# The first two blocks of a feed-forward, attention, feed-forward kernel: both k products ahead of r and v

### Which function is being tuned?

```python
def ffn(x):                       # x already layer-normalized
    x_prev = concatenate([zeros, x[:, :-1, :]], axis=1)
    xr = mu_r * x + (1.0 - mu_r) * x_prev
    xk = mu_k * x + (1.0 - mu_k) * x_prev
    r = sigmoid(xr @ W_r.T)
    k = square(relu(xk @ W_k.T))
    return r * (k @ W_v.T)

x = x + 0.5 * ffn(layernorm(x))
x = x + attention(layernorm(x))   # causal, one head of width 1024
x = x + 0.5 * ffn(layernorm(x))
```

### Which lines change?

Block 0 and block 1 get a common start. TensorE now computes the k product of block 0, with the transposes of tiles 4 to 7 between its parts, then the k product of block 1, then r and v of block 0, each tile by tile, and then r and v of block 1. Block 1 gets an xnf buffer and an xk buffer of its own, block 0 a relu buffer of its own; the bank plan of the first two blocks follows the new order. ScalarE copies the transposes of tiles 4 to 6 out of PSUM, and VectorE that of tile 7. VectorE takes the statistics of tiles 4 to 7 between the four pairs of chunks that it mixes for block 0, mixes xk of block 1 ahead of both xr, and takes the statistics of tiles 8 to 11 ahead of the first gates; ScalarE takes the four sigmoids of block 0 ahead of the normalizations of tiles 8 to 11. The loads of x tiles 4 to 7 are issued with the first four and no longer wait for the k weights; the first k weight chunk is issued one tile earlier, and the v weights are issued in pairs after the reciprocal deviations of tiles 4 to 7. Transposes of later key tiles wait for the buffers that now lie in their place.

```diff
     late = [4, 5, 6, 7, 0, 1, 2, 3]
-    for m in range(4):
-        put(("T", m), m)
+    for m, b in enumerate((6, 7, 2, 3)):
+        put(("T", m), b)
+    for oc, b in enumerate((0, 1, 4, 5, 6, 7, 2)):
+        put(("k", 0, oc), b)
+    for m in range(4, 7):
+        put(("T", m), 3)
+    put(("T", 7), 0)
+    put(("k", 0, 7), 3)
+    for oc, b in enumerate((4, 5, 6, 7, 2, 1, 0, 3)):
+        put(("k", 1, oc), b)
...
-        for oc in range(8):
-            put(("k", n, oc), (6, 7, 0, 1, 2, 3, 4, 5)[oc] if n == 1 else late[oc])
+        if n >= 2:
+            for oc in range(8):
+                put(("k", n, oc), late[oc])
         if n == 0:
-            for what, m, b in (("r", 0, 4), ("r", 1, 6), ("T", 4, 0), ("T", 5, 1), ("r", 2, 2), ("T", 6, 0), ("T", 7, 1),
-                               ("r", 3, 4), ("v", 0, 6), ("v", 1, 0), ("v", 2, 2), ("v", 3, 4)):
-                if what == "T":
-                    put(("T", m), b)
-                else:
-                    put((what, n, m), b, 2)
+            for what in "rv":
+                for m in range(4):
+                    put((what, n, m), (4, 6, 0, 2)[m], 2)
...
-    r_first = [at(f"r0_{k}", 1024, F32, aK + 32768 + 4096 * k) for k in range(2)]
+    r_first = [at(f"r0_{k}", 1024, F32, aK + 40960 + 4096 * k) for k in range(2)]
+    xk_second = at("xk1_1", 4096, BF16, aK + 8192)
+    relu_first = at("relu0", 4096, BF16, aK + 16384)
+    xnf_second = at("xnf1_1", 8 * W, BF16, aK + 24576)
...
     def sp_ffn1(e):
-        for t in range(4):
-            sp_x(e, t)
-        for k in range(8):
-            e.wait_ge(wk_ld[k], 16)
-        for t in range(4, 8):
+        for t in range(8):
             sp_x(e, t)
         for k in range(6):
             e.wait_ge(wv_ld[k], 16)
...
         e.wait_ge(half_set, 1)
         for t in range(4):
             pool_rstd1(e, t)
-            for k in ((), (0, 1), (), (2, 3, 4, 5, 6, 7))[t]:
+            for k in ((0,), (1,), (), (2, 3, 4, 5, 6, 7))[t]:
                 pool_weights(e, "wk", F1["wk"], k, wk_ld[k])
         for k in range(8):
             pool_weights(e, "wr", F1["wr"], k, wr_ld[k])
-        for k in range(8):
-            pool_weights(e, "wv", F1["wv"], k, wv_ld[k])
         for t in range(4, 8):
             pool_rstd1(e, t)
+            for k in (2 * t - 8, 2 * t - 7):
+                pool_weights(e, "wv", F1["wv"], k, wv_ld[k])
+        for t in range(8, 12):
+            pool_rstd1(e, t)
         pool_add(e, 0, 0)
-        pool_rstd1(e, 8)
-        pool_rstd1(e, 9)
         pool_add(e, 0, 1)
-        pool_rstd1(e, 10)
-        pool_rstd1(e, 11)
+        pool_rstd(e, 1, 0)
         pool_add(e, 0, 2)
-        for n in range(1, NB):
+        pool_rstd(e, 1, 1)
+        pool_add(e, 0, 3)
+        pool_rstd(e, 1, 2)
+        pool_rstd(e, 1, 3)
+        pool_add(e, 1, 0)
+        pool_add(e, 1, 1)
+        pool_rstd1(e, 12)
+        pool_rstd1(e, 13)
+        pool_rstd(e, 1, 4)
+        pool_rstd1(e, 14)
+        pool_add(e, 1, 2)
+        pool_rstd(e, 1, 5)
+        pool_rstd1(e, 15)
+        for n in range(2, NB):
             pool_add(e, n - 1, 3)
-            if n == 1:
-                pool_rstd(e, 1, 0)
-                pool_rstd(e, 1, 1)
             pool_rstd(e, 1, 4 * n - 2)
...
-    def pe_block0(e):
+    def pe_start(e):
 
         at_bank = {}
         for c in range(LEAD):
             e.wait_ge(wk_ld[c], 16)
             e.wait_ge(xk_done, c + 1)
-            for oc in range(8):
+            for oc in range(7):
                 if c == 0:
                     at_bank[oc] = wait_bank(e, ("k", 0, oc))
                 mm_k(e, 0, oc, c, at_bank[oc][0])
+            if c % 2 == 1:
+                pe_turn(e, 4 + c // 2)
         for c in range(LEAD, 8):
             e.wait_ge(wk_ld[c], 16)
         e.wait_ge(xk_done, 8)
-        for oc in range(8):
+        for oc in range(7):
             for c in range(LEAD, 8):
                 t = mm_k(e, 0, oc, c, at_bank[oc][0])
             t.then_inc(at_bank[oc][1], 1)
+        pe_turn(e, 7)
+        b, f = wait_bank(e, ("k", 0, 7))
+        for c in range(8):
+            t = mm_k(e, 0, 7, c, b)
+        t.then_inc(f, 1)
+        for c in range(LEAD):
+            e.wait_ge(xk_done, 8 + c + 1)
+            for oc in range(8):
+                if c == 0:
+                    at_bank[oc] = wait_bank(e, ("k", 1, oc))
+                mm_k(e, 1, oc, c, at_bank[oc][0])
+        e.wait_ge(xk_done, 16)
+        for oc in range(8):
+            for c in range(LEAD, 8):
+                t = mm_k(e, 1, oc, c, at_bank[oc][0])
+            t.then_inc(at_bank[oc][1], 1)
         for c in range(8):
             e.wait_ge(wr_ld[c], 16)
-            e.wait_ge(xr_done, c + 1)
-            for m in range(2):
-                if c == 0:
-                    at_bank[m] = wait_bank(e, ("r", 0, m))
-                t = mm_r(e, 0, m, c, at_bank[m][0])
-                if c == 7:
-                    t.then_inc(at_bank[m][1], 1)
-        for m in range(2, 4):
-            pe_turn(e, 2 * m)
-            pe_turn(e, 2 * m + 1)
-            b, f = wait_bank(e, ("r", 0, m))
-            for c in range(8):
-                t = mm_r(e, 0, m, c, b)
-            t.then_inc(f, 1)
-        e.wait_ge(sq_done, 8)
-        for c in range(LEAD):
-            e.wait_ge(wv_ld[c], 16)
-            for m in range(4):
-                if c == 0:
-                    at_bank[m] = wait_bank(e, ("v", 0, m))
-                mm_v(e, 0, m, c, at_bank[m][0])
-        for c in range(LEAD, 8):
+        for m in range(4):
+            pe_r(e, 0, m)
+        for c in range(8):
             e.wait_ge(wv_ld[c], 16)
         for m in range(4):
-            for c in range(LEAD, 8):
-                t = mm_v(e, 0, m, c, at_bank[m][0])
-            t.then_inc(at_bank[m][1], 1)
+            pe_v(e, 0, m)
 
...
+    def dve_pairs(e, n, j):
+
+        dve_diff(e, n, 2 * j, 2 * j + 2)
+        e.wait_ge(d_done, 4 * n + j + 1)
+        dve_mix(e, n, "xk", 2 * j, 2 * j + 2)
+
...
+    def dve_start(e):
+        for t in range(4):
+            dve_stats1(e, t)
         for m in range(4):
             dve_turn(e, m)
         for m in range(4):
@@ -894,30 +945,23 @@
         e.wait_ge(edge_set, 1)
         e.wait_ge(mu_ld, 16)
         for j in range(4):
-            dve_diff(e, 0, 2 * j, 2 * j + 2)
-            e.wait_ge(d_done, j + 1)
-            dve_mix(e, 0, "xk", 2 * j, 2 * j + 2)
-        e.wait_ge(xk_done, 8)
+            dve_pairs(e, 0, j)
+            if j == 0:
+                dve_edge(e, 0)
+            dve_stats1(e, 4 + j)
+        dve_turn(e, 7)
+        for t in range(4, 8):
+            wait_emptied(e, ("T", t))
+        e.wait_ge(edge_done, 1)
+        for j in range(4):
+            dve_pairs(e, 1, j)
         dve_mix(e, 0, "xr", 0, 8)
-        dve_edge(e, 0)
-
...
     def dve_ffn1(e):
-        for t in range(4):
+        dve_start(e)
+        for t in range(8, 12):
             dve_stats1(e, t)
-        dve_mix0(e)
-        for t in range(4, 8):
-            dve_stats1(e, t)
-        e.wait_ge(edge_done, 1)
-        for t in range(4, 8):
-            dve_turn(e, t)
-        dve_diff_all(e, 1)
-        dve_xk(e, 1, 0, 8)
-        dve_xr(e, 1, 0, 8)
-        dve_edge(e, 1)
         dve_gate(e, 0, 0)
         dve_gate(e, 0, 1)
-        dve_stats1(e, 8)
+        dve_stats2(e, 0)
         dve_gate(e, 0, 2)
+        dve_stats2(e, 1)
         dve_gate(e, 0, 3)
-        for t in range(9, 12):
-            dve_stats1(e, t)
-        dve_stats2(e, 0)
-        dve_stats2(e, 1)
-        for n in range(1, NB):
-            if n > 1:
-                dve_gate(e, n - 1, 3)
+        dve_stats2(e, 2)
+        dve_diff_all(e, 2)
+        dve_stats2(e, 3)
+        dve_xk(e, 2, 0, 8)
+        dve_gate(e, 1, 0)
+        dve_gate(e, 1, 1)
+        dve_stats1(e, 12)
+        dve_stats1(e, 13)
+        dve_xr(e, 2, 0, 8)
+        dve_edge(e, 2)
+        dve_stats2(e, 4)
+        dve_stats1(e, 14)
+        dve_gate(e, 1, 2)
+        dve_stats2(e, 5)
+        dve_stats1(e, 15)
+        for n in range(2, NB):
+            dve_gate(e, n - 1, 3)
             dve_stats2(e, 4 * n - 2)
             dve_stats2(e, 4 * n - 1)
             dve_stats1(e, 4 * n + 8)
...
+    def act_relu_first(e, lo, hi):
+        for oc in range(lo, hi):
+            p, h = wait_filled(e, ("k", 0, oc))
+            e.activation(relu_first[:, S * oc:S * oc + S], p, AF.Relu).then_inc(h, 1)
+
+    def act_turn(e, t):
+        dst, src, h = turned(e, t)
+        e.copy(dst, src).then_inc(h, 1)
 
     def act_gate(e, n, m):
         o = 4 * n + m
@@ -1138,24 +1193,39 @@
         e.activation(warm[:], half[:], AF.Sigmoid)
         for t in range(4):
             act_norm1(e, t)
+        for t in range(4, 7):
+            act_norm1(e, t)
+            act_turn(e, t)
+        act_relu_first(e, 0, 2)
+        act_norm1(e, 7)
+        act_relu_first(e, 2, 8)
         for oc in range(8):
-            act_relu(e, 0, oc)
-            if oc in (3, 5, 7):
```

(105 more changed lines are left out.)

### What did one profiled run look like?

One profiled execution on the slowest core, in us unless ns is written; L12 is line 12 of the kernel. 1 busy time (PEld: TensorE's weight loads), 2 busy tenths in 40 slices (PEclk: granted clock), 3 DMA queues, 4 the chain that ended last, 5 costly groups with the idle time before them and its releaser, 6 DMA issues.

```text
span 1456.8 us, 20342 instructions; the slowest of 8 cores (1451.0 to 1456.8 us)
## 1 busy us (share of the span) xinstructions
PE 1404.7 (96%) x6524; PEld 646.9 (44%) x6656; DVE 687.9 (47%) x1287; ACT 524.3 (36%) x852; POOL 362.7 (25%) x450
## 2 busy tenths in 40 slices
PE   5797999999999999999999999999999999999998
PEld 2343444444444444444444444444444444444443
DVE  6568888763400013433443435354566555544442
ACT  2454555555223223332232323233334433333322
POOL 4055554444400000010111111111233333223331
PEclk9999999999999999999999999999999999999999
DMA  7955665535760000443542435555596634454421
GB/s 142 208 133 141 152 167 148 151 95 127 163 116 0 0 1 8 101 104 83 119 90 69 121 85 111 127 137 116 143 194 181 216 120 122 124 146 146 146 101 73
DMA packets 205512, 172.12 MB, mean 118 GB/s; under 512 B 170448, under 2 KB 170448, under 8 KB 205408
## 3 DMA queue, kind: packets, MB, share of 16 engines
q1 hardware_dynamic: 179632, 92.05, 27.4%
q0 software_dynamic: 25312, 78.66, 20.5%
q10 hardware_dynamic: 464, 0.11, 0.0%
HBM read 92.38 MB, written 58.75 MB: 104 GB/s over the span
## 4 chain that ended last, share of the span: by engine, by line
PE 90%; DMA 4%; DVE 3%; POOL 2%; issue 2%; ACT 0%; SPq 0%; DVEq 0%; POOLq 0%; ACTq 0%
PE ps L798 15%; PE ps L817 15%; PE ps L649 14%; PE ps L642 14%; PE ps L636 13%; PE ps L774 8%; PE ps L786 8%; PE ps L761 4%; DMA wr<-wr 2%; DMA xs<-x 1%; DVE bn L858 1%; DMA S_n<-xn 1%; POOL xs L524 0%; DVE xk L886 0%; POOL rstd L508 0%
## 5 line engine op out<-in xcount | busy, mean ns | idle before, releaser
L642 PE MATMUL ps<-wr,xr 128*128 128x512 bf16 x1001 | 227.5, 381 | 12.6 <-DMA wr<-wr 7.2
L798 PE MATMUL ps<-K,Q 128*128 128x512 bf16 (+3 forms) x1133 | 231.9, 361 | 2.0 <-ACT Q L1217 0.9
L817 PE MATMUL ps<-V,pT 128*128 128x512 bf16 x1034 | 231.2, 379 | 1.1
L636 PE MATMUL ps<-xk,wk 128*128 128x512 bf16 x1004 | 225.2, 382 | 6.6 <-ACT relu L1121 2.8
L649 PE MATMUL ps<-wv,relu 128*128 128x512 bf16 x988 | 223.6, 382 | 8.2 <-DVE r L944 7.2
L1192 ACT ACTIVATE pc<-ps,nmax 128x512 bf16<-128x512 f32 (+1 forms) x144 | 93.7, 651 | 273.5 <-DVE nmax L1011 187.7
L798 PEld LDWEIGHTS ps<-K,Q 128*128 128x128 bf16 x1152 | 110.5, 98 | 123.3 <-issue 1.4
L642 PEld LDWEIGHTS ps<-wr,xr 128*128 128x128 bf16 x1024 | 99.8, 98 | 134.5 <-issue 16.5
L636 PEld LDWEIGHTS ps<-xk,wk 128*128 128x128 bf16 x1024 | 100.5, 98 | 128.4 <-issue 9.5
L817 PEld LDWEIGHTS ps<-V,pT 128*128 128x128 bf16 x1056 | 102.4, 98 | 120.8 <-issue 0.3
L649 PEld LDWEIGHTS ps<-wv,relu 128*128 128x128 bf16 x1008 | 99.0, 98 | 128.3 <-issue 11.1
(11 more groups left out here) (62 smaller groups left out, 1106.4 us busy)
## 6 DMA issues: line engine op xcount, KB each, us to landing
x<-S_x SPq DMA_DIRECT2D x64, 512.0 KB, 4.3
xs<-x SPq DMA_DIRECT2D x32, 512.0 KB, 4.8
S_x<-xs POOLq DMA_DIRECT2D x32, 512.0 KB, 3.3
S_x<-x POOLq DMA_DIRECT2D x32, 512.0 KB, 4.7
out<-x POOLq DMA_DIRECT2D x30, 512.0 KB, 3.0
S_n<-xn POOLq DMA_DIRECT2D x32, 256.0 KB, 5.9
wk<-wk POOLq DMA_DIRECT2D x16, 256.0 KB, 5.7
wr<-wr POOLq DMA_DIRECT2D x16, 256.0 KB, 10.6
```

Of the source, the lines that this page charges most:

```text
L636: return e.matmul(bank(b), c3(F["wk"], 1024)[:, c, 128 * oc:128 * oc + 128], c3(F["xk"])[:, c, :], start=(c == 0), stop=(c == 7))
L642: t = e.matmul(bank(b + h), c3(F["xr"][n % 2])[:, c, 128 * m:128 * m + 128], c3(F["wr"], 1024)[:, c, 512 * h:512 * h + 512], start=(c == 0 ...
L798: t = e.matmul(bank(p)[:, 0:w], q3[:, k, 128 * (i % 4):128 * (i % 4) + 128], K[:, c, k, 0:w], start=(k == 0), stop=(k == 7 and c < len(wid ...
L817: t = e.matmul(bank(p + h), c3(pT[g % RING], 128)[:, j, :], V[:, 4 * c + j, 512 * h:512 * h + 512], start=(a == 0 and j == 0), stop=(a == ...
```

### How long did it take before?

| | |
|---|---|
| median of 3 runs | 1456.03 us (1455.85 to 1456.74) |
| profiled execution: its own time | 1458.36 us |
| profiled execution: span of the slowest core | 1456.8 us |
| TensorE matmul busy | 1404.7 us, 96% |
| VectorE busy | 687.9 us, 47% |
| ScalarE busy | 524.3 us, 36% |
| GpSimd busy | 362.7 us, 25% |
| chain that ended last | TensorE 90%, DMA 4%, VectorE 3%, GpSimd 2% |

### What did the forecast say?

The prediction took TensorE, busy 96% of the span, as the bound: of about 26 us idle or slowly clocked, some 11 stay and 15 are won, so 1456 - 15 = 1441 us, from 1435 to 1450.

### What happened to the run time?

New time over old: 0.9892, so faster.

The changed kernel takes 1440.83 us against 1456.19 us before, a ratio of 0.9892 with a 95% interval of 0.9872 to 0.9911, or 15.4 us less. In the profiled executions the median core's span fell from 1453.6 to 1436.3 us, 17.3 us; the profiled execution before took 1458.36 us, more than its median. Some executions were disturbed, with a lower clock on part of the cores; all ratios leave them out.

What follows compares the result with a forecast made beforehand.

Steps and rivals of the forecast that it cites:

- VectorE's pace: Block 0's k product: VectorE needs about 4 us per pair of chunks against 3.0 of matmuls; some 4 us lost over four pairs.
- gates, banks and clock: First two blocks: gates, banks and lowered clock still cost about 2 us after the change.
- the room in the stretch: Block 0's k product to block 2's, 111.5 us: 384 matmuls need 84 us; about 26 us are idle or slowly clocked.
- the chain of tile 7, and the weights: Tile 7's statistics through block 1's first mix: about 3 us more; weights that land later: about 2 us.
- the lists behind: TensorE's 7.2 us wait for VectorE's gate: mostly removed, as block 2's mixing stands less late ahead of blocks 0 and 1.
- The way to the other side: Four x tiles hold the first k product by 13 us, gate wait stays, clock drops: about 1460 us; chance of slower 0.04.

Runs made afterwards that it cites:

- run 5: Not a follow-up run: words of "both kernels run 5 matmuls of 128 x 512", from 22 to 24 us, where "run" is a verb.

### Why was the prediction right?

1441 us was predicted and 1440.83 us measured. The main cause: TensorE's idle time in the first two blocks went, and block 2's k product began at 114.90 us instead of 133.46. No single part did it. With only the x tiles 4 to 7 loaded early, the kernel before gained 0.4% (5.8 us). With the r product of block 0 put back ahead of the second k product, the changed kernel took 0.48% of the time before (7 us) more, as TensorE again waited 5.9 us for r weights. With only the lists of VectorE and GpSimd put back, nothing was won at all, a ratio of 1.0028: 20 us hang on the order in which these two take the statistics of block 0's results and block 1's gates.

The direction and the main terms were right; that the number came out within 0.2 us is luck. Of some 26 us the prediction let 11 stay: 4 for VectorE's pace, 3 for tile 7, 2 for weights, 2 for gates, banks and clock. In the trace 4.1, 1.0, 0 and 2.7 us stayed, and 1.7 us of slow clock behind them on the slowest core. And the gain is 15.4 us between the medians but 17.3 us between the profiled executions.

**Right: the room in the stretch.** The prediction counted 384 matmuls and some 26 us of idle time or lowered clock in the 111.5 us from block 0's k product to block 2's, and said that idle time at the start is paid at the end. The stretch is now 92.9 us, 18.6 less, and 17.3 us less came out at the median core's end. Behind it little is left to wait for: from 140 us to the end TensorE's named waits are 4.2 us before and 3.0 us now. On the slowest core 1.7 us are given back right behind the stretch: block 2's k product follows a wait and takes 15.5 us instead of 13.8 (114.90 to 130.39).

**Right in sum: VectorE paces the first k product.** Four pairs of chunks, mixed with a tile's statistics between them, were to take VectorE about 4 us each, and some 4 us were to be lost. VectorE begins the mixes of the pairs at 21.08, 25.46, 29.35 and 33.25 us, 4.4 and then 3.9 us apart. From 21.98 to 42.96 us there are 20.98 us; 13.81 for the matmuls, about 2 for the four groups of transposes and the 1.04 of wait behind them leave 4.1. With the lists of VectorE and GpSimd put back the stretch is 20.98 us too (21.89 to 42.87), though its first 14 matmuls took 4.88 us instead of 5.27, so it isn't the matmuls that set it. But the loss is not 1 us a pair. Some 2.8 us of it lie ahead of the first transposes, where 14 matmuls that take 3.0 us at 13.81 per 64 have 5.84 us, and TensorE then waits for tile 4, whose statistics VectorE began at 22.49 us:

```profile
27.82 0.61 PE L659 MATMUL ps<-ident,xn 128*128 128x128 bf16 x8 [0.57 <-ACT xn L1145]
```

**Wrong in size: the chain of tile 7, and the weights.** Statistics, normalization, transpose and first mix of tile 7 were to cost 3 us, and the wait ahead of the second k product was 1.04. Weights that land later were to cost 2 us, and cost none: the r weights landed by 46.2 us instead of 53.7, earlier and not later. This step had the wrong sign. The earlier x tiles were booked as a cost alone, though the DMA engines were not full while x was landing (a busy share of 0.49 from 10 to 20 us in the trace before; 1.00 and 1.05 in the two halves of that time now), and what is loaded there no longer lies among the r weights. The Trainium skill, "Trainium Kernel Development and Optimization", Key Constraints, says that DMAs issued from the SP, ACT and POOL queues run on the same 16 DMA engines and interleave. The traces agree: the last of the r weights, issued by GpSimd, lands 7.5 us sooner when the x tiles, issued by SyncE, are no longer among them.

**Too small: gates, banks and clock.** 2 us were predicted; the wait ahead of block 2's k product is 2.7, and on the slowest core 1.7 us of lowered clock follow it. The wait is new. ScalarE's rows in the changed kernel:

```profile
110.53 1.24 ACT L1145 ACTIVATE xn<-xs,nb,rstd 128x1024 bf16<-128x1024 f32 x1 [11.82 <-POOL nb L529]
112.60 1.24 ACT L1145 ACTIVATE xn<-xs,nb,rstd 128x1024 bf16<-128x1024 f32 x1 [0.83 <-POOL nb L529]
113.75 1.00 ACT L1185 ACTIVATE r<-ps 128x1024 f32<-128x1024 f32 x1
```

The sigmoid at 113.75 us frees the bank that block 2's k product begins in, and stands behind two normalizations, of tiles 12 and 13, that waited for GpSimd. Their two reciprocal deviations stand in GpSimd's list behind two additions of 2.4 us, which follow VectorE's gates.

**Right in kind, far too small: the lists behind.** The prediction had TensorE's wait for block 1's gate, the product of v with the sigmoid of r, as one term of 7.2 us. Put back, the old lists of VectorE and GpSimd cost 20 us, and the kernel is then slower than before although its front is ahead of it: TensorE stood 7.4 and 12.0 us and ran slower behind both waits. The waits are no sum of independent terms. In the old lists the gate's time is set by x tile 12, its load, and block 0's results ahead of that; with both k products in front, block 0's v begins later (70.49 us instead of 65.08), so the gate comes later too (125.82 us instead of 122.97). The Trainium skill, "PSUM — Partial Sum Buffer", Engine vs sequencer instructions, states that the queues of ScalarE, VectorE and GpSimd are strictly first in, first out. The trace agrees: with the old lists VectorE stood 7.4 us for x tile 12, until 109.34 us, with block 1's gate behind it in its list, though the v product for that gate had been computed by 98.3 us.

**The way to the other side.** The prediction's way to a slower kernel was that x tiles 4 to 7 hold the first k product, as they share the DMA engines with the k weights, and that the gate wait stays, for 1460 us. The first half did not come: the first k product began at 21.98 us in both kernels. The second half alone, with the old lists of VectorE and GpSimd, made the changed kernel slower than before.

### What carries over to other kernels?

Waits at the start of a pipeline don't add up. When the front of one engine's list moves forward, follow each in-order engine behind it to its next wait on a load, and ask what urgent work stands behind that wait. Put work that needs only what has already landed in front of work that needs what is landing, and fill the DMA engines while they have room.

### What did the runs show of the hardware?

TensorE's clock falls after short waits, but not after each. The stretches around two such waits, first of the changed kernel, then of the kernel before with the x tiles early (the stretch, its length, busy time of PE, PEld, DVE, ACT and POOL, granted clock, DMA share, GB/s):

```profile
114.00:118.00 4.00, 2.88 (x7) 1.16 (x9) 3.60 (x8) 3.02 (x4) 1.84 (x5) 0.62 0.68 131
```

```profile
88.00:92.00 4.00, 4.00 (x13) 1.44 (x12) 1.65 (x4) 1.18 (x2) 3.10 (x7) 0.57 1.09 276
```

Behind the wait of 2.7 us the mean granted clock was 0.62 over 4 us, most of it at the lower level of 1.2 GHz; behind one of 3.27 us, 0.57. The same wait did not cost the same on all cores of one execution. In the changed kernel the eight cores all waited 2.7 us ahead of block 2's k product; cores 0, 3 and 4 then took 15.5 to 15.7 us for it, and the other five 13.97, at the full 2.4 GHz. Those three cores have the longest spans of the eight (1437.5 to 1439.3 us, the others 1434.6 to 1436.5). In the kernel before, the wait of 3.28 us ahead of block 1's r was followed by 7.07 us for 32 matmuls on cores 2 and 6, which is the full 2.4 GHz, and by 8.75 to 9.99 us on the other six. What decides between the cores is not shown. With the first two sigmoids of block 1 put back behind two key normalizations on ScalarE, waits of 1.4 and 1.2 us cost no clock on any of the eight cores: 7.07 us for 32 and 13.97 us for 64 matmuls.

The granted clock does not mark every slow stretch. From 22 to 24 us, at the start of block 0's k product, both kernels run 5 matmuls of 128 x 512 with a granted clock of 1.00; from 30 to 32 us the kernel before runs 11 at the same reading.
